# Gate-edge scatters and the type count of a fused graph network moved between stages

**Profiler page.** How to read it: one execution, slowest core, us unless ns; L and a number is a source line. 1 busy time by engine, 2 the same in 40 slices (tenths; PEclk the granted TensorE clock), 3 DMA queues, 4 the chain that set the end, 5 groups by cost and what they waited for, 6 DMA issues and landing times. The chain is left out here.

```text
span 3147.9 us, 40883 instructions
## 1 busy us (share of the span) xinstructions
PE 2244.2 (71%) x11566; PEld 1728.8 (55%) x11566; DVE 1899.5 (60%) x3798; ACT 1230.6 (39%) x3169; POOL 1767.2 (56%) x1702
## 2 busy tenths in 40 slices
PE   1597788888876217886599488887887979999100
PEld 0464566666654204554355266666665779999100
DVE  7753899999987302222455399999997631111536
ACT  0241566656553103332255355565653023333002
POOL 1026777777746564554233477777773037777232
PEclk9999888898987559998799798989898969999655
DMA  4624878888841222113577877887782023222213
GB/s 163 163 88 136 254 238 252 242 256 250 253 123 57 98 63 84 51 49 93 208 311 303 282 243 236 254 244 242 243 243 78 1 52 74 51 55 45 78 44 141
DMA packets 233371, 498.86 MB, mean 158 GB/s; under 512 B 60049, under 2 KB 115023, under 8 KB 228790
## 3 DMA queue, kind: packets, MB, share of 16 engines
q0 software_dynamic: 104528, 327.58, 33.6%
q1 hardware_dynamic: 126892, 166.68, 17.1%
q10 hardware_dynamic: 1744, 2.11, 0.2%
HBM read 374.01 MB, written 122.19 MB: 158 GB/s over the span
## 5 line engine op out<-in xcount | busy, mean ns | idle before, releaser
L884 POOL DMA_INDIRECT kv<-kvr_d,step_rel x440 | 473.5, 1076 | 152.6 <-issue 132.0
L884 POOL DMA_INDIRECT kv<-kv_d,step_src x440 | 474.8, 1079 | 145.8 <-issue 145.2
L993 PE MATMUL pm<-kv,pick 128*128 128x264 f32 (+1 forms) x1760 | 522.2, 447 | 4.9 <-issue 3.2
L980 PE MATMUL pq<-acc,hot 128*128 x1760 | 449.3, 401 | 50.0 <-ACT hot L915 38.8
L993 PEld LDWEIGHTS pm<-kv,pick 128*128 128x128 f32 x1760 | 363.1, 217 | 92.1 <-issue 20.8
L980 PEld LDWEIGHTS pq<-acc,hot 128*128 128x128 f32 x1760 | 350.3, 203 | 113.4 <-issue 59.2
L1050 DVE TENSOR_TENSOR prod<-pq,kv 128x1024 f32<-128x1024 f32 x220 | 268.6, 1221 | 78.5 <-issue 26.2
L2477 POOL DMA_INDIRECT rs<-gs_d,pair x256 | 259.9, 1015 | 83.8 <-issue 83.8
L1068 DVE TENSOR_TENSOR kv<-kv 128x512 f32<-128x512 f32 x440 | 283.2, 685 | 15.1 <-ACT kv L962 14.4
L922 ACT ACTIVATE gap<-iota,step_neg 128x128 f32<-128x128 f32 x880 | 278.4, 390 | 0.0
L1059 DVE TENSOR_REDUCE cs<-prod 128x32 f32<-128x1024 f32 (+1 forms) x220 | 266.8, 1213 | 0.3
(11 more groups left out here) (489 smaller groups left out, 4009.1 us busy)
## 6 DMA issues: line engine op xcount, KB each, us to landing
loc<-loc_d SPq DMA_DIRECT2D x220, 256.0 KB, 4.8
y_d<-y SPq DMA_DIRECT2D x100, 128.0 KB
ybuf<-y_d SPq DMA_DIRECT2D x5, 2560.0 KB, 9.8
tab<-tab_d SPq DMA_DIRECT2D x336, 32.2 KB
row<-low_d SPq DMA_DIRECT2D x32, 256.0 KB, 3.3
w<-in_W SPq DMA_DIRECT2D x2, 4096.0 KB
xs_d<-bare POOLq DMA_DIRECT2D x1, 7482.0 KB, 32.3
xs<-xs_d SPq DMA_DIRECT2D x56, 129.0 KB, 2.1
```

Of the source, the lines that this page charges most:

```text
L884: g.indirect_dma_start(kv[:, s % (RG * Q), 0:2 * D], None, kv_d, bass.IndirectOffsetOnAxis(idx_all[:, s:s + 1], 0), bounds_check=last_row, ...
L980: ins = pe.matmul(pq[n % 2][:, r * D:(r + 1) * D], hot[:, n % 2, r * P:(r + 1) * P], flat[:, W0:][:, bass.ds(node[0][n % 4 * 2 + r // 2], ...
L993: ins = pe.matmul(pm[n % 3][:, 0:W], pick[:, m % 2, 2 * i + r, :], kv[:, s, D:D + W], start=(r == 0), stop=(r == 1))
```

**Starting point.**

| What | before |
|---|---|
| time, median of 3 | 3147.08 us |
| time of the profiled execution | 3149.64 us |
| its span | 3147.9 us |
| PE busy | 2244.2 us (71%) |
| DVE busy | 1899.5 us (60%) |
| GpSimd busy | 1767.2 us (56%) |
| `L630` scatters of gate edges | x144, 996 ns each |

**Reference program.**

```python
x = x + gnn0(layernorm(x), src, dst)                    # attention over 50000 edges
x = x + moe0(layernorm(x))                              # 8 experts, the top 2 of each node
x = x + gnn1(layernorm(x), node_type_4, edge_type_8)    # typed: k, v, q weights by node type
x = x + moe1(layernorm(x), edge_index)                  # 4 experts; its gate is a graph
                                                        # attention over 32768 gate edges
# moe1's gate: segment max and segment sums over dst of the gate edges
e_max = segment_max(e, dst); denom = segment_sum(exp(e - e_max[dst]), dst)
agg = segment_sum(h[src] * alpha, dst)
# gnn1's typed projection
all_t = einsum('ni,tio->tno', x, W); out = all_t[node_type, arange(n)]
```

**Change tried.** Of each batch of 8 gate-edge tiles two are scattered inside `sort_edges` (64 in all). The other 192 go 56 to the projection, 40 to the end of the first attention, none to routing, 56 to the expert tiles (one each), 28 to `project1` (one a tile) and 12 to the end of the second attention. Node types are counted in `sort_edges`, and the 25 id scatters run there, one a batch from batch 4 on. The fills of memory with empty rows go from GpSimd's queue to ScalarE's. In moe1 groups 2 and 3 of the expert outputs get a buffer of their own and are fetched during `gate_scores`, group 4 at the start of `combine`.

```diff
-SCAT = (56, 100, 124, 236)
+BT = 8
+EARLY = 2
+REST = [t for t in range(GT) if t % BT >= EARLY]
+SCAT = (56, 96, 152, 180)
...
@@ sort_edges, gpsimd
-                g.dma_start(k.xs_d.rearrange("(j p) f -> p j f", p=P), bc(bare[:, :].unsqueeze(1), (P, XT + 2, D + 2))
-                            ).then_inc(s_bared, 16)
-                g.wait_ge(s_bared, 16)
...
+                g.iota(ids1[:, :], [[P, NT]], base=0, channel_multiplier=1).then_inc(s_ids, 1)
+                g.wait_ge(s_ids, 1)
+                g.wait_ge(s_trash, 16)
+                for n in range(NB):
+                    g.wait_ge(s_place, 2 * n + 2)
+                    for t in range(n * BT, n * BT + EARLY):
+                        g.indirect_dma_start(k.sort_d, bass.IndirectOffsetOnAxis(k.gplace[:, t:t + 1], 0), k.gpair[:, t, :],
+                                             None, bounds_check=GE - 1, oob_is_err=True).then_inc(s_sorted, 16)
+                    t = n - 4
+                    if t == 0:
+                        g.wait_ge(s_tslot, 1)
+                    if 0 <= t < NT:
+                        g.indirect_dma_start(k.nid_d, bass.IndirectOffsetOnAxis(tslot_i[:, t:t + 1], 0), ids1[:, t:t + 1],
+                                             None, bounds_check=(XT1 + 1) * P - 1, oob_is_err=True).then_inc(s_idd, 16)
+                g.wait_ge(s_idd, 16 * NT)
+                g.wait_ge(s_sorted, 16 * EARLY * NB)
...
@@ sort_edges, vector
+                def type_slots():
+                    done(e.tensor_scalar(tiles[:, :], k.iota[0:1, 0:32], float(P), None, ALU.mult))
...
                 for n in range(NB + 1):
+                    if n == 3:
+                        type_slots()
...
@@ route
-            scatter_edges(k, block, SCAT[1], SCAT[2])
...
@@ experts_by_tile, gpsimd
-                edge = SCAT[2]
-                for t in range(NT):
-                    g.indirect_dma_start(k.nid_d, bass.IndirectOffsetOnAxis(tslot_i[:, t:t + 1], 0), ids1[:, t:t + 1], None,
-                                         bounds_check=(XT1 + 1) * P - 1, oob_is_err=True).then_inc(s_ids, 16)
                 for j in range(XT):
                     g.wait_ge(s_yk, j + 1)
...
-                    for t in range(edge, min(edge + 2, SCAT[3])):
-                        g.indirect_dma_start(k.sort_d, bass.IndirectOffsetOnAxis(k.gplace[:, t:t + 1], 0), k.gpair[:, t, :],
-                                             None, bounds_check=GE - 1, oob_is_err=True).then_inc(s_sorted, 16)
...
+                    t = REST[SCAT[1] + j]
+                    g.indirect_dma_start(k.sort_d, bass.IndirectOffsetOnAxis(k.gplace[:, t:t + 1], 0), k.gpair[:, t, :],
+                                         None, bounds_check=GE - 1, oob_is_err=True).then_inc(s_sorted, 16)
...
@@ project1, gpsimd
+                    t = REST[SCAT[2] + j]
+                    g.indirect_dma_start(k.sort_d, bass.IndirectOffsetOnAxis(k.gplace[:, t:t + 1], 0), k.gpair[:, t, :],
+                                         None, bounds_check=GE - 1, oob_is_err=True).then_inc(s_sorted, 16)
...
@@ gate_scores, sync
+                for g in (2, 3):
+                    fetch_y(k, sp, yrest[:, g - 2, :, :], g, s_yin)
+                sp.wait_ge(s_yin, 32)
...
@@ combine, sync
+            fetch_y(k, sp, yrest[:, 2, :, :], 4, s_yin)
             for g in range(NT // GROUP):
                 t = g * GROUP
                 sp.wait_ge(s_x[g], GROUP * E)
-                if g + 2 < NT // GROUP:
-                    fetch_y(k, sp, ybuf, g + 2, s_yin[g + 2])
```

More of the change, by code:

```diff
@@ L165, in graph_tables @@
     k.npcol = k.sb(ctx, "npcol", [P, 1])
+    k.of_type = k.sb(ctx, "of_type", [1, 32], I32)
 def structure(k, wqkv):
@@ L397, in sort_edges @@
         trash = k.sb(c, "trash", [P, XT1 + 1], I32)
+        ntype = k.sb(c, "ntype", [P, NT], I32)
+        ids1 = k.sb(c, "ids1", [P, NT], I32)
+        tslot_i = k.sb(c, "tslot_i", [P, NT], I32)
+        kind = k.sb(c, "kind", [P, NT])
+        real = k.sb(c, "real", [P, 1])
+        typ = k.sb(c, "typ", [P, NT, T1])
+        tin = k.sb(c, "tin", [P, NT, T1])
+        ttot = k.sb(c, "ttot", [P, T1, NT])
+        tgoes = k.sb(c, "tgoes", [P, T1, NT])
+        tupto = k.sb(c, "tupto", [P, T1, NT])
+        tfull_i = k.sb(c, "tfull_i", [P, T1], I32)
+        tfull = k.sb(c, "tfull", [P, T1])
+        tbase = k.sb(c, "tbase", [P, T1])
+        tslot = k.sb(c, "tslot", [P, NT, T1])
+        tplace = k.sb(c, "tplace", [P, NT])
+        tspare = k.sb(c, "tspare", [P, 1])
+        tiles = k.sb(c, "tiles", [1, 32])
+        tlater = k.sb(c, "tlater", [1, T1 - 1, 32])
+        tof_f = k.sb(c, "tof_f", [1, 32])
         pT = [k.ps(c, f"pT{i}") for i in range(2)]
@@ L408, in sort_edges @@
         s_row = [k.sem(f"row_in{b}") for b in range(2)]
-        s_bare, s_bared = k.sem("bare_ready"), k.sem("bare_stored")
+        s_bare, s_bared, s_xsd = k.sem("bare_ready"), k.sem("bare_stored"), k.sem("rows_bared")
+        s_sorted = k.sem("edges_sorted")
+        s_nt, s_typ, s_tcnt, s_tslot, s_trash, s_ids, s_idd = [k.sem(x) for x in
+            ("types_in", "types_chosen", "types_counted", "type_slots", "trash_stored", "ids_ready", "ids_put")]
         with k.block() as block:
@@ L415, in _ @@
                 sp.dma_start(k.gpair[:, :, :], io["gpair"]).then_inc(s_in, 16)
+                sp.dma_start(ntype[:, :], io["ntype_t"]).then_inc(s_nt, 16)
                 sp.wait_ge(s_low, 1)
@@ L468, in _ @@
                 ins.then_inc(s_count, 1)
+                pe.wait_ge(s_const, 5)
+                pe.wait_ge(s_typ, 1)
+                rows = typ[:, :, :].rearrange("p t x -> p (t x)")
+                pe.matmul(pL[0][:, 0:NT * T1], before[:, :], rows, start=True, stop=True)
+                pe.matmul(pL[0][:, 128:128 + NT * T1], ones[:, :], rows, start=True, stop=True).then_inc(s_tcnt, 1)
                 pe.wait_ge(s_sum, 1)
@@ L527, in _ @@
             def _(a):
+                a.wait_ge(s_zero, 1)
+                a.wait_ge(s_bare, 3)
+                a.dma_start(k.nid_d.rearrange("(j p) f -> p j f", p=P), trash[:, :].unsqueeze(2),
+                            allow_slow_non_contiguous=True).then_inc(s_trash, 16)
+                a.dma_start(k.x_d[NP:].rearrange("(j p) f -> p j f", p=P), bc(zero[:, 0:D].unsqueeze(1), (P, XT1, D))
+                            ).then_inc(s_bared, 16)
+                a.dma_start(k.q_d[N:NP], zero[0:NP - N, 0:D]).then_inc(s_bared, 16)
+                for half in range(2):
+                    a.dma_start(k.kvr_d.rearrange("(n r) d -> n (r d)", r=8)[N:NP, half * 8 * D:(half + 1) * 8 * D],
+                                zero[0:NP - N, 0:8 * D]).then_inc(s_bared, 16)
+                a.dma_start(k.xs_d.rearrange("(j p) f -> p j f", p=P), bc(bare[:, :].unsqueeze(1), (P, XT + 2, D + 2))
+                            ).then_inc(s_xsd, 16)
                 a.wait_ge(s_begin, 1)
@@ L539, in _ @@
                                      ).then_inc(s_same, 1)
+                    if n == NB // 2:
+                        a.wait_ge(s_xsd, 16)
+                        a.dma_start(k.xs_d.rearrange("(j p) f -> p j f", p=P)[:, :, D:D + 1].bitcast(I32),
+                                    spare[:, :].unsqueeze(2), allow_slow_non_contiguous=True).then_inc(s_xsd, 16)
+                a.wait_ge(s_xsd, 32)
+                a.wait_ge(s_bared, 64)
             @block.vector
@@ L543, in _ @@
                 done = Chain(e, s_v)
+                flat = lambda a: a[:, :, :].rearrange("p x t -> p (x t)")
                 e.wait_ge(s_in, 32)
@@ L569, in _ @@
                 turned_hot(0)
+                e.wait_ge(s_nt, 16)
+                done(e.tensor_scalar(real[:, :], k.pcol[:, :], float(N - (NT - 1) * P), None, ALU.is_lt))
+                done(e.tensor_copy(kind[:, :], ntype[:, :]))
+                done(e.tensor_tensor(typ[:, :, :], bc(k.iota[:, 0:T1].unsqueeze(1), (P, NT, T1)),
+                                     bc(kind[:, :].unsqueeze(2), (P, NT, T1)), ALU.is_equal))
+                done(e.tensor_scalar(typ[:, NT - 1, :], typ[:, NT - 1, :], real[:, 0:1], None, ALU.mult))
+                e.sem_inc(s_typ, 1)
                 e.wait_ge(s_const, 5)
@@ L607, in places @@
                     e.tensor_copy(k.gplace[:, t:t + BT], place[:, b, :]).then_inc(s_place, 1)
+                def type_slots():
+                    done(e.tensor_scalar(tiles[:, :], k.iota[0:1, 0:32], float(P), None, ALU.mult))
+                    done(e.memset(tgoes[:, :, :], 1.0))
+                    done(e.memset(tgoes[:, :, 0:1], 0.0))
+                    done(e.tensor_scalar(tspare[:, :], k.pcol[:, :], float(XT1 * P), None, ALU.add))
+                    done(e.scalar_tensor_tensor(tspare[:, :], real[:, :], 0.0, tspare[:, :], ALU.is_equal, ALU.mult))
+                    done(e.tensor_tensor_scan(flat(tupto), flat(tgoes), flat(ttot), 0.0, ALU.mult, ALU.add))
+                    done(e.tensor_scalar(tfull[:, :], tupto[:, :, NT - 1], float(P - 1), None, ALU.add))
```

(90 more changed lines are left out.)

59 lines of the change are left out of this document (2 added, 57 removed).

**Estimate beforehand.** Stages end at barriers, so each counts alone; GpSimd's scatter issue was to bound the sort. Terms 48 - 17 - 5 + 3 - 5 = +24 us, shaded to 3168 us, range 3138 to 3192.

**After the run.** New time over old: 1.0058, so slower.

The changed kernel takes 3170.86 us, the median of 5 runs (3165.37 to 3173.12), beside 3149.80 us for the kernel before (5 runs, 3146.26 to 3157.28). The ratio is 1.0058 with a 95% interval of 1.0042 to 1.0074, so it is slower by 0.6%, some 21 us.

| From the mark before to | before, us | after, us | difference |
|---|---|---|---|
| first instruction of the sort (59.42 and 58.56) | 59.4 | 58.6 | -0.9 |
| first scatter in the projection of gnn0 | 150.9 | 207.2 | +56.3 |
| first row scatter of dispatch | 852.6 | 849.5 | -3.1 |
| first fetch of project1 | 457.0 | 435.3 | -21.8 |
| first scatter behind the second attention | 885.7 | 888.8 | +3.1 |

What follows compares the result with a forecast made beforehand.

Steps and rivals of the forecast that it cites:

- The sort: End of sort_edges: 89 scatters at 1.28 us each outlast the compute; projection starts near 260 us instead of 210, +48 us.
- outlast the compute: In the sort: two or three scatters a batch take longer than its compute; 83 left after the fourth batch, 106 us, to 254.
- Routing and dispatch: Routing: TensorE is already busy, so taking 24 scatters away gives nothing; dispatch: type count ran under row scatters, nothing.
- The expert tiles: Expert stage: first output, ready at 1150, no longer behind 32 us of id scatters, -17 us; one scatter fewer a tile, -5.
- The way to the other side: Expert loop held by output-put-to-buffer-reload latency: 56 tiles give back 50 us, not 5; time 3126 us; no separate chance.
- project1: In project1: TensorE busy 37.82 of 40 us, GpSimd 15.26; a fourth issue a tile fits, +3 us.
- gate_scores and combine: moe1's end: VectorE's 9.85 us wait and another go, gate_scores waits about 6 us longer, engines hinder each other: -5 us.

**Why the prediction was right in its time and sum, and wrong in parts of it.**

The main cause of the measured outcome is the sort: its end moved from 210.35 to 265.80 us, by 55 us, while everything else gave back 32 us. Two things hold it there, at nearly the same height. GpSimd has 89 indirect DMAs to issue at 1.28 us each, behind the first places at 122.4 us. And 25 of them, the id scatters, slow the loads of destination rows so much that the compute ends at 246.7 in place of 204.5 us. Each alone costs nearly as much as both. With 89 indirect DMAs in the sort of which 25 wrote to places far apart, the row loads stayed healthy and the projection started at 257.9 us, 47.6 later than before. With the 25 id scatters alone it started at 259.0 us, 48.7 later. With the 64 edge scatters alone it started at 230.4 us, 20.1 later.

- **The sort, predicted +48 us, measured +55.** The mechanism of this step, issue time, is right, and by itself it is worth what was predicted: the run with healthy row loads gives 47.6 us. The issues were predicted to end at 254 us and ended at 251.6. (A start near 260 is 49.7 us behind 210.35; the sum carries 48.) Two things were missing. The prediction held that scatters "outlast the compute", as if the compute kept its own pace; it didn't, as the run with the ids alone shows. And the stretch from the last issue to the projection, estimated at 6 us, took 14.2 us: 10.1 to the first VectorE operation of the next stage and 4.1 for the layer norm scales. The kernel before had the measure for it, in dispatch: its last row scatter was made at 1129.32 and GpSimd's next indirect DMA came at 1136.80, 7.5 us later.
- **Routing and dispatch, predicted nothing, measured nothing.** From the first scatter at the attention's end to the first instruction of dispatch both kernels take 109.5 us, with and without the 24 scatters in routing. In the kernel before TensorE was busy 18.0 of the 18 us from 1019 to 1037, at a granted clock of 0.50, beside the scatters. From there to dispatch's first row scatter 1.0 us was saved.
- **The expert tiles, predicted -17 us for the ids and -5 for the second edge scatter, measured -21.8 together.** The sum was right by luck. The step that put the first output ready at 1150 us, held back by the issue of the ids, is wrong: in the kernel before it was ready at 1165.3 us and waited 3.5 us for GpSimd, in the changed kernel 0.8. What the ids cost is transfers that land late. The first input loads took 14.9 us (median) from issue to landing, in place of 4.5, which made the first output 9.7 us later; the first two puts of outputs took 12.1 us in place of 2.4, which held the reload of the input buffers and cost 11.4 us more. With the ids alone put back, and still one edge scatter a tile, the stretch took 457.1 us, the 457.0 of before, so the second edge scatter gave nothing, and from the third output to the last the kernel before is no slower with two a tile (284.5 us) than the changed kernel with one (285.0). One run doesn't fit: where 28 of the 56 tiles had a second edge scatter and no ids stood in front, that same part took 293.3 us and the whole stretch 443.3, 8 more than with none. Why is open.
- **The way to the other side, 50 us back from the expert loop, didn't come.** The third output was 23.7 us nearer to the stage's start, and the whole stage was no better than that at its end.
- **project1, predicted +3 us, measured +3.1** with the attention behind it; 1.3 of that stand before the attention's first fetch. TensorE was busy 38.25 of 40 us, as before (37.82).
- **gate_scores and combine, predicted -5 us, measured -9.6.** The later end of gate_scores was put at 6 us and is 3.6; combine gave 13.2. The prediction was right that the waits of VectorE, 19.7 us in all, go, and that VectorE and GpSimd hinder each other. Its sum leaves some 9 us for that, and it was 6.6: the first 20 operations of VectorE take 10.6 us more beside GpSimd's eight additions (29.23 in place of 18.62), but the last 40 take 15.91 us once those are done, 4.0 less than before. This part was read from the traces and not run alone.

That the total came within a microsecond of the sum (+23.5 us in the profiled executions, +24 predicted) is in part luck as well: the sort was 7 us too low, and combine (4.6 us) and small gains elsewhere (some 4 us), for which the sum had nothing, made up for it.

What of the slowed row loads is shown and what not. VectorE waited 57.8 us for rows with 25 scatters of 4 bytes side by side, 27.3 us with 8 bytes side by side, 8.4 us with rows of 64 bytes, and 9.3 us with 4 bytes at places far apart. So 4-byte elements side by side do it, and the same elements far apart, or rows of 64 bytes, don't. The Trainium skill, DMA: Bandwidth & Descriptors, Specifications, says that transfers below 512 bytes make the DMA engine read, modify and write. By that rule the 4-byte scatters to places far apart would do so as well, and they did no harm, so small size alone isn't the cause. That such writes wait for one another when they touch the same stretch of memory would fit all four runs; but the target tensors also differ in size (15, 30, 238 and 131 KB, in that order), and no run holds one of the two fixed. The cause inside the transfer stays open.

**What to carry to other kernels.**

Before work is hung into a stage as "free" because an engine idles there, count its issues against the stage's length (89 at 1.28 us don't fit into the 79 us between the first and the last places), and then ask what its transfers do to the loads that the stage waits for. An indirect scatter of small elements to consecutive addresses is a bad neighbour: look at how long the transfers beside it take from issue to landing (here 14.9 us for input loads that take 4.5 without it), and spread its targets or keep it away from stages that wait for DMA. Where two limits stand at nearly the same height, an experiment that removes only one shows little of what it removed (here at most 9 us of some 48); read each limit's own mark, not the total.

**What the runs showed of the hardware.**

- 25 indirect scatters of 128 elements of 4 bytes, to neighbouring addresses, in 100 us raised the wait for row loads of 256 KB from 8.0 us in all to 54.0 us, and the median landing of such a load from 3.2 to 6.8 us, though they moved 12.8 KB together. To addresses far apart they added nothing (9.3 us beside 64 edge scatters, 8.8 with those alone); with 8 bytes side by side it was 27.3 us; with 64 bytes each, 8.4 us.
- Issued one behind the other at the head of the expert stage, the same 25 scatters raised the landing of four input loads of 129 KB from 4.5 to 14.9 us (median) and that of the first two puts of outputs from 2.4 to 12.1 us.
- The cost showed as DMA share without traffic: 0.77 busy at 59 GB/s in the run with the ids alone, 0.35 at 104 GB/s in the kernel before, both from 146 to 206 us.
- Behind a stage whose last work is an indirect DMA the next stage's first VectorE operation came 7.5 to 12.3 us after that was issued (218.8 to 226.3 us with the ids put back, 251.6 to 261.7 us in the changed kernel, 251.6 to 263.9 us with half the edge scatters); behind the sort of the kernel before, which had none, it came 1.1 us after the last VectorE operation of the sort.
